# Token routing of a mixture of experts, made inside the attention loop, with a shorter inverse map

**Profile.** One profiled execution on the slowest core, in us unless ns is written; L12 is line 12 of the kernel. 1 busy time (PEld: TensorE's weight loads), 2 busy tenths in 40 slices (PEclk: granted clock), 3 DMA queues, 4 the chain that ended last, 5 costly groups with the idle time before them and its releaser, 6 DMA issues.

```text
span 802.4 us, 13673 instructions
## 1 busy us (share of the span) xinstructions
PE 688.3 (86%) x4846; PEld 537.1 (67%) x4847; DVE 411.0 (51%) x956; ACT 279.2 (35%) x558; POOL 219.4 (27%) x223
## 2 busy tenths in 40 slices
PE   0999958999999688999867999998673899999996
PEld 0944424776676547676545777777673899999995
DVE  5469995665665462305524445545336444444441
ACT  1288751222222431202633455454310233233320
POOL 1900006677766480011200000000100223322321
PEclk9999987999999985959957999999755799999998
DMA  5000001111112290000000000000490111101110
GB/s 198 1 0 0 1 1 59 48 52 39 39 57 61 68 405 2 0 3 0 1 1 1 15 16 15 21 15 16 153 339 1 28 35 39 34 31 32 35 26 0
DMA packets 36300, 37.89 MB, mean 47 GB/s; under 512 B 4727, under 2 KB 32700, under 8 KB 36252
## 3 DMA queue, kind: packets, MB, share of 16 engines
q1 hardware_dynamic: 33036, 32.11, 12.1%
q0 software_dynamic: 2208, 5.12, 2.2%
q10 hardware_dynamic: 1008, 0.03, 0.1%
HBM read 26.77 MB, written 5.11 MB: 40 GB/s over the span
## 4 chain that ended last, share of the span: by engine, by line
PE 59%; DVE 15%; issue 14%; POOL 7%; ACT 3%; DMA 2%; POOLq 0%; SPq 0%; DVEq 0%; ACTq 0%
PE banks L1991 11%; PE banks L2002 10%; DVE arena L980 5%; PE banks L1857 3%; PE banks L1767 3%; DVE ybuf L1270 2%; PE banks L1833 2%; PE banks L1878 2%; POOL arena L420 2%; PE banks L1883 2%; PE banks L1896 2%; DVE arena L992 2%; PE banks L1892 2%; POOL arena L405 2%; PE banks L1707 2%
## 5 line engine op out<-in xcount | busy, mean ns | idle before, releaser
L2002 PE MATMUL banks<-arena,prob_b 128*128 x368 | 83.1, 379 | 0.0
L1991 PE MATMUL banks<-ybuf 128*128 128x128 f32 x560 | 80.9, 281 | 0.0
L1991 PEld LDWEIGHTS banks<-ybuf 128*128 128x128 f32 x560 | 74.4, 198 | 1.1
L2002 PEld LDWEIGHTS banks<-arena,prob_b 128*128 128x128 f32 x368 | 68.2, 190 | 8.4
L1517 PE MATMUL banks<-featT,ybuf 128*128 128x512 f32 x160 | 71.1, 608 | 0.5 <-DVE dts L956 0.5
L878 ACT ACTIVATE prob_b<-banks,gate_w 128x128 f32<-128x128 f32 x92 | 26.2, 367 | 117.0 <-PE banks L1991 117.0
L1270 DVE TENSOR_REDUCE ybuf<-banks 128x12 f32<-128x1848 f32 (+1 forms) x32 | 46.2, 1442 | 31.6 <-PE banks L1857 31.6
L1517 PEld LDWEIGHTS banks<-featT,ybuf 128*128 128x128 f32 x160 | 31.1, 195 | 39.7 <-issue 39.5
L544 POOL DMA_INDIRECT out<-featT,dts x23 | 23.3, 1015 | 122.9 <-DVE featT L1450 122.9
L524 POOL TENSOR_TENSOR xres<-xres,ybuf 128x256 f32 x16 | 11.6, 724 | 152.1 <-DVE ybuf L1290 152.1
L980 DVE SCALAR_TENSOR_TENSOR arena<-arena,conv_w 128x512 f32<-128x512 f32 x72 | 48.9, 744 | 7.5 <-ACT arena L593 7.5
(11 more groups left out here) (341 smaller groups left out, 1438.5 us busy)
## 6 DMA issues: line engine op xcount, KB each, us to landing
arena<-W1T SPq DMA_DIRECT2D x8, 1024.0 KB, 13.4
arena<-W2T SPq DMA_DIRECT2D x8, 1024.0 KB, 11.8
arena<-arena SPq DMA_DIRECT2D x16, 384.0 KB, 3.1
xres<-x SPq DMA_DIRECT2D x4, 512.0 KB, 5.7
x_rows<-xres SPq DMA_DIRECT2D x16, 128.0 KB, 1.7
ybuf<-attn_in_wT SPq DMA_DIRECT2D x1, 1288.0 KB, 11.5
featT<-b SPq DMA_DIRECT2D x8, 128.0 KB, 5.6
w_out<-attn_out_wT SPq DMA_DIRECT2D x1, 512.0 KB, 12.5
```

What stands on the lines that cost most here:

```text
L1991: m = pe.matmul(bank[2 * p + half][:, f * P:(f + 1) * P], w1_now[k][p][:, (4 * half + f) * P:(4 * half + f + 1) * P], xsT[:, p, k, :], sta ...
L2002: m = pe.matmul(bank[4 + p][:, 0:D], hidT[:, p, f, :], w2_of[:, ds(e * NFF + f, 1), :].rearrange("p a n -> p (a n)"), start=(f == 0), stop ...
```

**Starting point.**

| stretch (us) | what runs | TensorE busy (us) | VectorE busy (us) | granted TensorE clock |
|---|---|---|---|---|
| 440 to 555 | attention loop | 107.90 of 115 | 59.32 | 1.00 |
| 570 to 600 | norms, routing logits | 21.68 of 30 | 11.16 | 0.55 |
| 600 to 623 | counts, slots, inverse map | 7.57 of 23 | 14.26 | 0.50 |
| 623 to 640 | first experts | 14.89 of 17 | 7.05 | 0.77 |
| 640 to 660 | experts | 20.00 of 20 | 9.49 | 1.00 |
| 660 to 790 | experts | 130.00 of 130 | 58.27 | 1.00 |

**Computes.**

```python
def ffn(x, Wr, br, W1, b1, W2, b2):          # 8 experts, 256 -> 1024 -> 256
    xf = x.reshape(-1, 256)
    expert_idx = argmax(xf @ Wr.T + br, axis=-1)
    h = relu(einsum('td,efd->etf', xf, W1) + b1[:, None, :])
    y = einsum('etf,edf->etd', h, W2) + b2[:, None, :]
    return y[expert_idx, arange(xf.shape[0])].reshape(x.shape)

x = x + attn(layernorm(x), ...)
x = x + xattn(layernorm(x), ctx_1024, mask, ...)
x = x + ffn(layernorm(x), Wr, br, W1, b1, W2, b2)
```

**Modification.**

- In the attention loop VectorE takes the statistics of tile t-2 and subtracts its mean (`center`) between the two maxima of tile t+1. TensorE turns tile t-3 (`turn_tokens`), ScalarE copies it, TensorE multiplies it with the routing weights (`route`), and VectorE copies the raw products out (`keep_logits`). The reciprocal deviation and the bias are applied to all logits at once after the loop.
- The routing constants are cast at the loop's third turn, and the table of the square root is loaded ahead of its use.
- Counts over tiles are a sum by doubling, in four steps on padded copies; the totals come from a product of ones with the sums, also added on top of the count inside the tile. The first block of each expert is a sum by doubling, too.
- Slot, block and place are integers, found by a shift and a mask. The one-hot matrices of the inverse map are bfloat16 with two rows for each block (the tile's first token, and the place in the tile) instead of three in float32.
- Mean and reciprocal deviation are stored with the residual: `x2_rows` has rows of 258 numbers, whose last two are stored in one transfer ahead of W2. The rows of b2 are loaded before the last tile's residual is stored, instead of after W2.
- The block experts are found before the inverse map's result is read, not after.

```diff
...
-        x2_rows = nc.dram_tensor("x2_rows", [B * T, D], F32, kind="Internal").ap()
+        ROW = D + 2
+        x2_rows = nc.dram_tensor("x2_rows", [B * T, ROW], F32, kind="Internal").ap()
...
                              (br_row, a["br"].partition_broadcast(P))):
                 sp.dma_start(dst, src).then_inc(S("route_w_loaded"), 16)
             for t in range(NT):
+                if t == NT - 1:
+                    sp.wait_ge(S("q_mm"), NT)
+                    for e in range(NE):
+                        sp.dma_start(b2_rows[:, e, :], a["b2"][e].partition_broadcast(P)).then_inc(S("w2_loaded"), 16)
                 sp.wait_ge(S("x2_ready"), t + 1)
-                sp.dma_start(x2_rows[t * P:(t + 1) * P, :], xres[:, t, :]).then_inc(S("x2_stored"), 16)
+                sp.dma_start(x2_rows[t * P:(t + 1) * P, 0:D], xres[:, t, :]).then_inc(S("x2_stored"), 16)
+            sp.wait_ge(dve_once, at("ln3_rstd"))
+            sp.dma_start(x2_rows[:, D:ROW].rearrange("(t p) c -> p t c", p=P), mv[:, :, :]).then_inc(S("x2_stored"), 16)
             sp.wait_ge(S("pv_mm"), NT)
             for e in range(NE):
                 sp.dma_start(w2[:, e, :, :], a["W2T"][e].rearrange("(f p) d -> p f d", p=P)).then_inc(S("w2_loaded"), 16)
-            for e in range(NE):
-                sp.dma_start(b2_rows[:, e, :], a["b2"][e].partition_broadcast(P)).then_inc(S("w2_loaded"), 16)
...
                                        ).then_inc(S("x2_ready"), 1)
             last_token = pool.to_reg(B * T - 1)
-            pool.wait_ge(S("x2_stored"), 16 * NT)
+            pool.wait_ge(S("x2_stored"), 16 * (NT + 1))
...
             for t in range(2):
                 keep_q_rows(t)
                 keep_q(t)
+            def keep_tokens(t):
+                act.wait_ge(S("x3_turned"), t + 1)
+                if t >= 2:
+                    act.wait_ge(S("route_mm"), t - 1)
+                act.activation(xcT[:, t % 2, :, :], bank[7][:, D:2 * D].rearrange("p (k n) -> p k n", k=KD), ACT.Copy).then_inc(S("x3T_ready"), 1)
             for t in range(NT):
                 if t + 2 < NT:
                     keep_q_rows(t + 2)
+                if t >= 3:
+                    keep_tokens(t - 3)
                 if t:
                     keep_o(t - 1)
                 if t + 2 < NT:
                     keep_q(t + 2)
                 exp_scores(t)
+            keep_tokens(NT - 3)
             keep_o(NT - 1)
+            act.activation(red[:, 0, 0:1], eps_col[:, :], ACT.Sqrt)
+            keep_tokens(NT - 2)
             act.wait_ge(dve_once, at("ln3_var"))
             act.activation(nrm[:, 0, :], mv[:, :, 1], ACT.Sqrt, bias=eps_col[:, :]).then_inc(act_once, reached("ln3_sd"))
-            for j in range(NT // GT):
-                if j >= 2:
-                    act.wait_ge(S("route_mm"), j - 1)
-                for q in range(2):
-                    act.wait_ge(S("x3_turned"), 2 * j + q + 1)
-                    act.activation(x3T[j % 2][:, 2 * q:2 * q + 2, :, :],
-                                   bank[2 * (j % 2) + q][:, :].rearrange("p (t k n) -> p t k n", t=2, k=KD), ACT.Copy
-                                   ).then_inc(S("x3T_ready"), 1)
+            keep_tokens(NT - 1)
...
             max_scores(0, 0)
             max_scores(0, 1)
             add_max(0)
+            def center(t):
+                dve.wait_ge(S("bn_done"), 2 * NT + t + 1)
+                i = dve.bn_aggr(mv[:, t, :], stats[:, t, :]).then_inc(S("ln_agg"), 1)
+                if t == NT - 1:
+                    dve.wait_ge(S("ln_agg"), 3 * NT)
+                    dve.sem_inc(dve_once, reached("ln3_var"))
+                dve.wait_ge(S("ln_agg"), 2 * NT + t + 1)
+                if t >= 2:
+                    dve.wait_ge(S("x3_turned"), t - 1)
+                dve.tensor_scalar(xc[:, t % 2, :], xres[:, t, :], mv[:, t, 0:1], None, ALU.subtract).then_inc(S("x3_ready"), 1)
+            def keep_logits(t):
+                dve.wait_ge(S("route_mm"), t + 1)
+                dve.tensor_copy(route_raw[:, t, :], bank[7][:, 0:NE]).then_inc(S("logits_ready"), 1)
             for t in range(NT):
                 if t + 1 < NT:
                     max_scores(t + 1, 0)
+                if t >= 2:
+                    row_stats(t - 2)
+                    center(t - 2)
+                if t + 1 < NT:
                     max_scores(t + 1, 1)
+                if t >= 3:
+                    keep_logits(t - 3)
+                if t + 1 < NT:
                     add_max(t + 1)
+                if t == 2:
+                    dve.wait_ge(pool_once, at("counters_set"))
+                    dve.tensor_copy(desc, desc_i)
+                    dve.tensor_copy(thr, thr_i)
+                    dve.tensor_copy(first_f, first_i)
+                    dve.tensor_copy(place_f, place_i)
+                    dve.tensor_copy(slot_n, slot_i)
+                    dve.tensor_copy(blk_n, blk_i).then_inc(dve_once, reached("iotas_ready"))
                 if t >= 1:
                     weigh(t - 1)
-                if t >= 2:
-                    row_stats(t - 2)
+            row_stats(NT - 2)
+            center(NT - 2)
             weigh(NT - 1)
-            row_stats(NT - 2)
+            keep_logits(NT - 3)
             row_stats(NT - 1)
-            dve.wait_ge(S("bn_done"), 3 * NT)
-            for t in range(NT):
-                dve.bn_aggr(mv[:, t, :], stats[:, t, :]).then_inc(S("ln_agg"), 1)
-            dve.wait_ge(S("ln_agg"), 3 * NT)
-            dve.tensor_copy(nrm[:, 5, :], mv[:, :, 0]).then_inc(dve_once, reached("ln3_var"))
+            center(NT - 1)
+            keep_logits(NT - 2)
             dve.wait_ge(act_once, at("ln3_sd"))
-            dve.reciprocal(nrm[:, 0, :], nrm[:, 0, :]).then_inc(dve_once, reached("ln3_rstd"))
+            dve.reciprocal(mv[:, :, 1], nrm[:, 0, :]).then_inc(dve_once, reached("ln3_rstd"))
+            keep_logits(NT - 1)
             dve.wait_ge(dve_once, at("ln3_rstd"))
+            dve.wait_ge(dve_once, at("iotas_ready"))
             dve.wait_ge(S("route_w_loaded"), 16 * 3)
...
-            dve.wait_ge(pool_once, at("counters_set"))
-            dve.tensor_copy(desc, desc_i)
-            dve.tensor_copy(thr, thr_i)
-            dve.tensor_copy(token_f, token_i)
-            dve.tensor_copy(slot_n, slot_i)
-            dve.tensor_copy(blk_n, blk_i).then_inc(dve_once, reached("iotas_ready"))
-            dve.wait_ge(dve_once, at("iotas_ready"))
...
                 dve.wait_ge(S("route_step"), links[0])
             links = [0]
+            link(dve.tensor_tensor(logits, route_raw, along(mv[:, :, 1], NE), ALU.mult))
+            link(dve.tensor_tensor(logits, logits, across(br_row, NT), ALU.add))
             link(dve.tensor_reduce(best, logits, AX, ALU.max))
             link(dve.tensor_tensor(hot, logits, along(best, NE), ALU.is_equal))
             link(dve.tensor_tensor(hot, hot, across(desc, NT), ALU.mult))
             link(dve.tensor_reduce(best, hot, AX, ALU.max))
             dve.tensor_tensor(hot, across(desc, NT), along(best, NE), ALU.is_equal).then_inc(dve_once, reached("hot_ready"))
-            link(dve.memset(before[:, 0, :], 0.0))
+            dve.wait_ge(dve_once, at("hot_ready"))
+            def shifted_sum(dst, src, n, by):
+                return dve.tensor_tensor(dst[:, PADS:, :], src[:, PADS:, :], src[:, PADS - by:PADS + n - by, :], ALU.add)
+            link(shifted_sum(sum_a, hot_pad, NT, 1))
+            link(shifted_sum(sum_b, sum_a, NT, 2))
+            link(shifted_sum(sum_a, sum_b, NT, 4))
+            shifted_sum(sum_b, sum_a, NT, 8).then_inc(dve_once, reached("prefix_ready"))
+            dve.wait_ge(pe_once, at("count_mm_1"))
+            link(dve.tensor_tensor(blocks_c, along(bank[5][:, 0:NE], NT), across(thr, NE), ALU.is_gt))
+            H0 = NE // 2
+            link(dve.tensor_reduce(blk_sums[:, 0, H0:], blocks_c, AX, ALU.add))
+            for src, dst, by in ((0, 1, 1), (1, 2, 2), (2, 1, 4)):
+                link(dve.tensor_tensor(blk_sums[:, dst, H0:], blk_sums[:, src, H0:], blk_sums[:, src, H0 - by:H0 + NE - by], ALU.add))
+            first_blk, last_blk = blk_sums[:, 1, H0 - 1:H0 + NE - 1], blk_sums[:, 1, H0:]
             dve.wait_ge(pe_once, at("count_mm_2"))
-            tile_n = bank[5][:, 0:NT * NE].rearrange("p (t e) -> p t e", e=NE)
-            for t in range(NT):
-                link(dve.tensor_tensor(before[:, t + 1, :], before[:, t, :], tile_n[:, t, :], ALU.add))
-            link(dve.tensor_tensor(blocks_c, along(before[:, NT, :], NT), across(thr[:, 0:NT], NE), ALU.is_gt))
-            link(dve.memset(first_blk[:, 0:1], 0.0))
-            link(dve.tensor_reduce(first_blk[:, 1:], blocks_c, AX, ALU.add))
-            for e in range(1, NE):
-                link(dve.tensor_tensor(first_blk[:, e + 1:e + 2], first_blk[:, e + 1:e + 2], first_blk[:, e:e + 1], ALU.add))
-            link(dve.tensor_tensor(slot_t, bank[4][:, 0:NT * NE].rearrange("p (t e) -> p t e", e=NE), before[:, 0:NT, :], ALU.add))
```

(153 more changed lines are left out.)

6 lines of the change are left out of this document (1 added, 5 removed).

**Effect.** New time over old: 0.9606, so faster.

| kernel | executions (us) | median |
|---|---|---|
| before | 804.08, 804.64, 808.42, 810.31 | 806.53 |
| changed | 770.41, 779.66, 782.04, 788.10 | 780.85 |

The ratio of the times is 0.9606, with a 95% interval from 0.9483 to 0.9728. The ratio takes undisturbed executions alone, which are the two fastest of the changed kernel (770.41 and 779.66 us) and all four of the kernel before. The profiled execution took 788.1 us, its span is 786.4 us.

The account below looks back on a forecast made before the run. TensorE was taken to pace the attention loop, and an engine-to-engine chain of 50 us the stretch behind it. 808.4 + 3 (loop) - 30 (chain) + 3 (W2's load) gave about 784 us, range 776 to 795.

Parts of the forecast that it names:

- The choice of expert: Behind the attention loop: the last tile's norm, turn, product and VectorE steps go, so it is ready 21 us earlier.
- 8 us of counts: From the choice of expert to the inverse product: 12.3 us become about 8, as a doubling replaces two serial chains.
- the inverse product: Behind the counts: the product of 7.07 us becomes about 3, paced by VectorE's one-hots.
- One small term: Before the first gather: the block experts, moved ahead, give 0.8 us.
- the sum of 30 us: From the last attention turn to the first gather: all savings together about 30 us, first gather at 590.
- The loop: Attention loop: routing product fills TensorE's 0.43 us wait, centring just fits VectorE's idle time; 0.25 us for 13 turns, 3 us slower.
- What was given back: Start of the experts: W2's load ends near 597, first gathers run against it, first experts wait a little; 3 us lost.
- a second step: Ahead of the attention loop: no term for any change; the sum starts from the whole 808.4 us.
- The feared way out: Small stores take 26 us, holding W2 and gathers; centring 0.4 us late each turn: 806 us. Within 1%: chance 0.04.

**Why the prediction was nearly right in its sum and missed in its range.**

**The main cause.** The chain from the last attention turn to the first gather of the experts fell from 50.7 to 19.5 us, 31.2 us less, because the routing products are made inside the attention loop and the counts and the inverse map have fewer and shorter steps. The prediction had about 30. W2's load, which had been hidden under the old chain, took 5 to 8 us of the gain back. With the routing products put back behind the loop and all else as changed, the choice of expert came 20.7 us later after the loop, and the kernel took 369.3 us from the start of the attention loop to the end, against 359.2 and 356.1 us with the change and 379.6 and 379.7 us without it.

**The chain, step by step.** The choice of expert was to come 21 us earlier; it took 8.4 instead of 29.6 us after the last attention turn, 21.1 us less. From there to the first gather 21.1 us became 11.0, where the prediction summed 8 us of counts, 3 us for the inverse product and 0.9 us behind it. The counts up to the product took 6.9 us (12.3 before), the product 2.05 (7.07 before), and from its end to the gather it is 2.07 us (1.75 before). Of this, bfloat16 for the map is 4.7 us: with float32 alone put back the product took 7.03 us again; what the sums by doubling bring, about 5.4 us, is read from the traces and has no run of its own. One small term failed: finding the block experts earlier was to give 0.8 us and gave nothing. In the trace before they run from 619.51 to 620.46 us, and the gather that starts at 620.34 waited for the places of the tokens, ready at 619.37, and not for them. The counts and the product were about 1 us shorter each than said, so the misses cancel and the sum of 30 us held, in part by luck.

**The loop.** The prediction was that TensorE's 0.43 us wait for the second maximum would take the routing product, that centring would fit into VectorE's idle time, and that the loop would be 3 us longer. It is 2.6 us longer (149.5 against 146.9 us), and back at 146.9 with routing behind it. VectorE still idles 0.60 us before the second maximum, and the routing product fills the 0.43 us in which TensorE waited. This step held.

**What was given back: this step failed in its size.** The prediction had W2 land at 597 us on the clock of the trace before, 27 us after the last attention turn, and a loss of 3 us. W2 let TensorE go only 37.4 us after that turn in one trace of the change (at 614.15 us) and 36.0 us after it in the other. The first two points made W2 late, the third is a loss beside it:

- The 17.86 us beside W2's eight transfers in the trace before was read as the load. It is the time over which they are issued; each lands a median of 11.8 us after its issue. The DMA engines ran at 347 GB/s until 601 us there, with the rows of b2 behind W2. 8.4 MB at that rate are 24 us.
- The 2,048 stores of eight bytes stand ahead of W2. From 581 to 588 us the rate is only 103 GB/s in one trace of the change; with these stores moved ahead of the loop it is 269 GB/s in the same place. W2 was then through in 29.7 us after its first issue, not 33.2 or 31.8. The Trainium skill states in its page DMA: Bandwidth & Descriptors, section Specifications, that transfers need at least 512 B each for the full rate; the 103 GB/s beside stores of eight bytes agree in direction.
- The first gathers run against W2: 9.1 us from gather to first expert product instead of 5.9. With W2 never loaded it was 5.77 us, and 5.80 with routing behind the loop.

Together the gathers cost 3.2 us (9.1 less 5.9), and the wait with the clock behind it 1.9 and 5.0 us in the two traces (178.1 and 181.1 us from the first expert product to the end, 176.2 before): 5 and 8 us, where 3 were said. 1.7 us of the 8 are a clock that fell behind the longer wait. From the loop's start the change is worth 20.5 and 23.5 us (379.6 less 359.15 and 356.08). The prediction's 24 us (808.4 to 784) are a little more than that.

**The range: a second step failed, and this one took the result out of it.** The sum put at nothing, without a reason, what lies ahead of the attention loop: it took the 808.4 us of the kernel before whole and changed only what comes after the loop's start. The comparison gives a ratio of 0.9606, which is 774.8 us on the median before, 806.53, just below the range of 776 to 795 us. That is 31.8 us gained, where the traces show 20.5 and 23.5 us from the loop's start on. The larger loss to W2 can't be the reason, since it makes the kernel slower. The median after, 780.85 us, is inside the range, and a second comparison, beside the experiments, gave 0.9841, or 791 us on its median before, 803.81: the two ratios differ by far more than the mis-sized term.

Single executions scatter that much, and the fastest have the highest mean granted clock. The changed kernel took 770.4 us at a clock of 0.933 and 779.7 at 0.920, beside 782.0 at 0.901 and 788.1 at 0.891. The kernel before can do it too: of seven executions beside the experiments one took 789.35 us, at 0.923, and the others 799.9 to 805.5 us, at 0.883 to 0.902. So fast executions are not a work of the change. (Among the slower ones the order is not kept: the changed kernel took 780.0 us at 0.901 and 784.9 at 0.910.) In eight traces the loop started at anything from 419.1 to 427.3 us, while each piece from there to the first expert product agreed within 0.2 us wherever its code was the same. In the stretch from 300 to 360 us, which the change does not touch, the granted clock was 0.59 in the trace where the loop started at 427.25 us, and 0.69 where it started at 419.12:

```profile
core 0 of [0], span 786.4 us
core 0: us, PE busy (x) PEld busy (x) DVE busy (x) ACT busy (x) POOL busy (x), PEclk, DMA share, GB/s
300.00:360.00 60.00, 55.07 (x227) 39.24 (x227) 12.14 (x51) 8.16 (x27) 0.96 (x1) 0.59 0.00 1
...
```

```profile
core 0 of [0], span 788.4 us
core 0: us, PE busy (x) PEld busy (x) DVE busy (x) ACT busy (x) POOL busy (x), PEclk, DMA share, GB/s
300.00:360.00 60.00, 53.77 (x247) 40.31 (x247) 14.29 (x60) 9.76 (x32) 3.59 (x15) 0.69 0.01 1
...
```

The traces with 0.64 to 0.68 lie between, in the same order. That stretch is not all of it: in the two traces of the changed kernel the first large product starts at 32.6 and at 39.1 us, and yet the loop at 427.25 and 427.02. In both it starts later than the 422.8 and 423.0 us of the kernel before, so they show no gain ahead of the loop; the kernels of the experiments, whose code ahead of the loop is that of the changed one, started it at 419.1 to 424.3 us. The 8 to 11 us by which the ratio exceeds the traces (31.8 less 23.5 and 20.5) are therefore chance as far as is known, and not an effect of the change: the executions of 770.4 and 779.7 us were not traced, and what made them fast stays open. So does why the clock differs there from execution to execution.

**The feared way out.** The prediction's way to no gain was small stores of 0.2 us each on 16 engines, 26 us ahead of W2, with centring late by 0.4 us a turn. The 0.2 us are shown by no run: all 2,048 stores had landed 6.6 us after their issue, which is at most 0.05 us each on 16 engines, an estimate. They held W2 back by 2 to 3.5 us, and centring was never late: in a turn it ends 0.6 us ahead of the scores that VectorE then waits for.

**What to carry to other kernels.**

When a serial chain behind a busy loop is shortened, ask at once what used to be hidden beneath it: here a load of 24 us had finished under the old chain and ended last under the new one, and took 5 to 8 of 31 us back. Read a load's length from the stretch in which the DMA engines are busy, not from the time over which its transfers are issued, and keep many small stores out of the queue ahead of it. And where the clock granted ahead of the change moves the whole time by more than the term in question, compare pieces of the trace from a common point behind it.

**What the hardware showed that was not expected.**

- A VectorE operation can be held for as long as GpSimd fills memory. In the one trace with such fills, the subtraction of a mean on 128 x 256 float32 took 4.60 us instead of 0.35 while GpSimd made six fills of 0.95 us each, and it ended with the last of them; the statistics of the same tile, 0.43 us, ran beside the fills and were not held. The Trainium skill, page SBUF — State Buffer, section Who interferes with whom, says of VectorE's modes that use two ports for one operand, which `tensor_scalar` can enter, that whoever issues first gets the pair of ports shared with GpSimd for its whole instruction and the other "fully blocks". The trace agrees with such a block, though it does not show the mode; here it went over several fills in a row, not one.
- In two traces of the same kernel TensorE's granted clock had come back to 1.00 by 608 us (2.4 GHz). After a wait for W2 of 3.88 us it fell again: 0.68 from 614 to 616 us, 0.50 (1.2 GHz) from 616 to 618 and 0.96 from 618 to 620. After a wait of 2.46 us it stayed at 1.00. From the end of the wait to the end of the kernel this makes 172.3 and 170.6 us, 1.7 us apart.
- Sixteen products with 46 columns take 7.03 us in float32, with 69 columns 7.07 us, both at a granted clock of 0.50; the number of columns made next to no difference.
